# Gated cross-attention and feed-forward, two layers: queries projected between two key halves, and a normalisation gathered in one place

## What was changed

In the first attention the unit X 1 moves from the fourth quarter to the end of the third, Q 0 moves between K (0, 0) and K (0, 1), and places of later units move with them; OT 1 moves from slot 6 to slot 4. The high part of the context is rounded by ScalarE in two halves, at other points of the walk, and the low part by VectorE no longer waits for all of it and stands ahead of the low parts of slot 4j + 2. The second normalised half of the input moves from (2, 6) to (2, 5). In the second attention both halves are normalised at (2, 2), where the second was at (2, 3).

```diff
-                 ("X", 0, far)],
-                [("K", (0, 0), far), ("X", 1, far), ("K", (0, 1), far), ("Q", 0, far), ("K", (1, 0), far),
+                 ("X", 0, far), ("X", 1, far)],
+                [("K", (0, 0), far), ("Q", 0, far), ("K", (0, 1), far), ("K", (1, 0), far),
                  ("Q", 1, far)])[q]
...
-        {("K", (2, 0)): (0, 0), ("OT", 0): (2, 2), ("K", (2, 1)): (2, 4), ("OT", 1): (6, 6), ("Q", 2): (6, 6),
+        {("K", (2, 0)): (0, 0), ("OT", 0): (2, 2), ("K", (2, 1)): (2, 4), ("OT", 1): (4, 4), ("Q", 2): (6, 6),
          ("OP", 0): (8, 10), ("OP", 1): (12, 14)},
         {("K", (3, 0)): (0, 0), ("K", (3, 1)): (2, 2), ("Q", 3): (4, 4), ("M", 0): (6, 6), ("V", 4): (6, 8),
-         ("V", 5): (10, 12), ("X", 0): (14, 14)},
-        {("K", (0, 0)): (0, 2), ("X", 1): (4, 4), ("K", (0, 1)): (6, 6), ("Q", 0): (8, 8), ("K", (1, 0)): (10, 12),
-         ("Q", 1): (14, 14)})
+         ("V", 5): (10, 12), ("X", 0): (12, 12), ("X", 1): (14, 14)},
+        {("K", (0, 0)): (0, 2), ("Q", 0): (4, 4), ("K", (0, 1)): (6, 6), ("K", (1, 0)): (8, 10),
+         ("Q", 1): (12, 14)})
...
-            def split_ctx(b, kh, after):
+            def split_ctx(b, kh, after, parts=(0, 1)):
...
-                act.wait_ge(ctx_in, (b.index * 2 + kh + 1) * 16)
-                if b.number != 0:
-
-                    act.wait_ge(parts_saved[kh], b.index * 16)
-                nc.scalar.activation(chl[:, 0, :, kh * MK:(kh + 1) * MK], c32[:, :, :], ACT.Copy).then_inc(ctx_hi, 1)
+                if parts[0] == 0:
+                    act.wait_ge(ctx_in, (b.index * 2 + kh + 1) * 16)
+                    if b.number != 0:
+
+                        act.wait_ge(parts_saved[kh], b.index * 16)
+                for n in parts:
+                    chunks = slice(n * KC // 2, (n + 1) * KC // 2)
+                    nc.scalar.activation(chl[:, 0, chunks, kh * MK:(kh + 1) * MK], c32[:, chunks, :],
+                                         ACT.Copy).then_inc(ctx_hi, 1)
...
                     if stacked and unit[:2] == ("K", (KC - 1, 1)) and (b + 2).exists():
-                        split_ctx(b + 2, 0, None)
-                    if stacked and q == 2 and unit[:2] == ("X", 0):
-                        split_ctx(b + 2, 1, None)
+                        split_ctx(b + 2, 0, None, (0,))
+                    if stacked and q == 2 and unit[:2] == ("X", 1):
+                        split_ctx(b + 2, 1, None, (0,))
...
                     if b.exists():
                         exponentials(b, q * HC + j)
+                    if stacked and (q, j) in ((2, 1), (3, 0)) and (b + 2).exists():
+                        split_ctx(b + 2, q - 2, None, (1,))
...
-                dve.wait_ge(ctx_hi, b.index * 2 + kh + 1)
+                dve.wait_ge(ctx_hi, b.index * 4 + kh * 2 + 2)
...
-                if c == 0:
-                    dve.wait_ge(ctx_hi, b.index * 2 + kh + 1)
+                if c % 2 == 0:
+                    dve.wait_ge(ctx_hi, b.index * 4 + kh * 2 + c // 2 + 1)
...
                         maximum(b + 1, h, 1)
+                    next_context(2 * j + 1)
                     if stacked:
                         for unit in slots[4 * j + 2]:
                             unit_step(unit)
-                    next_context(2 * j + 1)
...
-            NORMALISED = {(2, 4): [0], (2, 6): [1]} if stacked else {(2, 2): [0], (2, 3): [1]}
+            NORMALISED = {(2, 4): [0], (2, 5): [1]} if stacked else {(2, 2): [0, 1]}
```

## The computation

```python
def xattn0(xn, ctx):            # 16 heads of 32
    q, k, v = xn @ Wq.T, ctx @ Wk.T, ctx @ Wv.T          # split into heads
    attn = softmax(q @ k.T / sqrt(32))
    return (attn @ v) @ Wo.T

x = x + tanh(g_xattn[0]) * xattn0(layernorm(x), ctx)     # first attention, tag a0
x = x + tanh(g_ffn[0])   * bit_ffn(layernorm(x))
x = x + tanh(g_xattn[1]) * xattn1(layernorm(x), ctx, mask)   # second attention, tag a1: 8 heads of 64, masked
x = x + tanh(g_ffn[1])   * fp4_ffn(layernorm(x))
```

## The kernel as it stood

| what | value |
|---|---|
| median of 3 runs | 2224.13 us (2219.16 to 2231.52) |
| profiled execution, its own time | 2225.15 us |
| its span | 2223.4 us |
| TensorE matmuls busy | 1949.8 us (88%) |
| VectorE busy | 1488.3 us (67%) |
| ScalarE busy | 948.1 us (43%) |
| GpSimd busy | 1201.5 us (54%) |
| mean granted TensorE clock | 0.944 |

### Profiler output for the unedited kernel

One profiled execution on the slowest core, in us unless ns is written; L12 is line 12 of the kernel. 1 busy time (PEld: TensorE's weight loads), 2 busy tenths in 40 slices (PEclk: granted clock), 3 DMA queues, 4 the chain that ended last, 5 costly groups with the idle time before them and its releaser, 6 DMA issues. The chain is left out here.

```text
span 2223.4 us, 42254 instructions
## 1 busy us (share of the span) xinstructions
PE 1949.8 (88%) x15208; PEld 1376.2 (62%) x15208; DVE 1488.3 (67%) x2752; ACT 948.1 (43%) x1289; POOL 1201.5 (54%) x1470
## 2 busy tenths in 40 slices
PE   5798898898897478989678999999999977899997
PEld 3466676676676377777445666666666664455553
DVE  4776776776765479898444666666666546898973
ACT  3276666666667573333132434344344443111111
POOL 4175766766655453232321467577576422787763
PEclk9899999999997589999888999999999988999998
DMA  7454444344330321111163344444444521011100
GB/s 205 103 128 110 103 121 118 103 115 119 101 95 22 126 75 34 41 33 33 53 196 93 92 133 145 126 133 145 136 131 129 178 62 38 24 33 38 33 24 29
DMA packets 184011, 208.67 MB, mean 94 GB/s; under 512 B 61480, under 2 KB 145704, under 8 KB 183336
## 3 DMA queue, kind: packets, MB, share of 16 engines
q1 hardware_dynamic: 183848, 206.46, 32.8%
HBM read 138.61 MB, written 67.53 MB: 93 GB/s over the span
## 5 line engine op out<-in xcount | busy, mean ns | idle before, releaser
L709 POOL TENSOR_TENSOR a_p_hl<-a_p,a_p_hl 125x448 bf16<-125x448 f32 x540 | 564.9, 1048 | 500.9 <-ACT a_p_hl L842 472.7
L1008 DVE TENSOR_REDUCE a_nm<-a_psum 112x1 f32<-112x750 f32 x256 | 237.3, 934 | 127.7 <-PE a_psum L1262 126.2
L832 ACT ACTIVATE a_p<-a_psum 125x1344 f32<-125x1344 f32 x192 | 247.8, 1291 | 149.2 <-PE a_psum L1242 137.9
L842 ACT ACTIVATE a_p_hl<-a_p 125x1344 bf16<-125x1344 f32 x192 | 254.1, 1323 | 97.3 <-PE a_psum L1280 93.3
L1280 PEld LDWEIGHTS a_psum<-a_v_st,a_p_hl 125*128 125x128 bf16 x4608 | 179.9, 99 | 39.4 <-issue 18.9
L1280 PE MATMUL a_psum<-a_v_st,a_p_hl 125*128 125x65 bf16 (+2 forms) x4608 | 191.3, 196 | 10.3 <-POOL a_p_hl L709 4.1
L1913 PE MATMUL f_conv<-f_u,f_taps 128*128 128x224 f32 x768 | 161.3, 360 | 22.3 <-DVE f_u L1765 21.4
L1152 PE MATMUL a_psum<-a_chl,a_w 128*128 128x375 bf16 x768 | 147.2, 339 | 30.9 <-DVE a_w L899 15.5
L1262 PE MATMUL a_psum<-a_k_st,a_q_st 96*112 96x375 bf16 x512 | 131.1, 343 | 42.3 <-DVE a_nm L1008 25.1
L1913 PEld LDWEIGHTS f_conv<-f_u,f_taps 128*128 128x128 f32 x768 | 141.7, 191 | 31.8 <-DVE f_u L1765 27.1
L1152 PE MATMUL a_psum<-a_chl,kept_w 128*128 128x375 bf16 x768 | 137.5, 332 | 23.8 <-DVE kept_w L899 17.9
(11 more groups left out here) (251 smaller groups left out, 4057.8 us busy)
## 6 DMA issues: line engine op xcount, KB each, us to landing
a_k<-a_k_tmp SPq DMA_DIRECT2D x64, 375.0 KB, 3.0
a_k_st<-a_k SPq DMA_DIRECT2D x96, 187.5 KB, 3.3
kept_k<-a_k SPq DMA_DIRECT2D x96, 187.5 KB, 3.4
a_c<-in_ctx_t SPq DMA_DIRECT2D x16, 750.0 KB, 5.8
ctx_parts<-a_chl SPq DMA_DIRECT2D x16, 750.0 KB, 9.6
a_chl<-ctx_parts SPq DMA_DIRECT2D x16, 750.0 KB, 6.1
a_q_st<-a_q SPq DMA_DIRECT2D x192, 56.0 KB, 2.2
rounded<-a_fw SPq DMA_DIRECT2D x24, 352.0 KB, 3.8
```

Of the source, the lines that this page charges most:

```text
L709: ins = nc.gpsimd.tensor_tensor(p_hl[0:MC, h % 2, 1, cols], p32[0:MC, h % 2, cols], p_hl[0:MC, h % 2, 0, cols], ALU.subtract)
L832: nc.scalar.activation(p32[0:MC, par, :].rearrange("p (b n) -> p b n", b=3), st[0:MC, :, 0:2 * S], ACT.Exp, scale=scale).then_inc(exp_done, 1)
L842: nc.scalar.activation(p_hl[0:MC, par, 0, :], p32[0:MC, par, :], ACT.Copy).then_inc(phi_done, 1)
L1008: ins = nc.vector.tensor_reduce(out, sm_[0:HALF, 0:2, 0:MK], AX.XY, ALU.max, negate=True)
```

## On the chip

The edit saved 2.4% of the run time.

| what | before | after |
|---|---|---|
| median | 2227.41 us (4 runs, 2219.16 to 2231.52) | 2173.36 us (4 runs, 2169.75 to 2177.55) |
| ratio | | 0.9756, 95% interval 0.9728 to 0.9784 |
| span of the profiled execution | 2223.4 us | 2168.0 us |
| mean granted TensorE clock | 0.944 | 0.953 |

The change takes 54 us off, 2.4%.

What follows compares the result with a forecast made beforehand. The prediction took TensorE to bound both attentions: four shortened waits give 36 us at most, less 12 us given back, net about 24 us, from 2224 to 2200 us, with a range of 2188 to 2215 us.

Steps and rivals of the forecast that it cites:

- The seam: First attention, next row's scores waiting for queries: sending queries ahead of the second key half gains 14 of 16.6 us.
- The margin of the keys: First attention: the second key half now lands last, its margin thin, so only 14 of 16.6 us counted.
- The feared way to the other side: Later key half misses the seam, extra scalar piece delays GpSimd: 2.5 us more per row, about 2235 us; slower by over 0.5%: 0.03.
- The context split: First attention, second key half waiting 11.4 us for the split: earlier vector pieces and halved scalar piece gain 10 us.
- The second turned output: First attention, output projection waiting 12.4 us: second turn one head earlier gains half, 6 us, as its bank may wait.
- The second attention: Input transposes wait 7.1 us for the second normalised half; normalising both before the last maximum gains 6 us.
- What would be given back: Third quarter: longer VectorE queue where TensorE awaits maxima, plus the next wait behind each removed one, cost 12 us.

## Looking back

### Why the prediction was right in its direction and wrong in its size

The measured gain is 54 us, 0.9756 (0.9728 to 0.9784), and its main cause is the seam of the first attention, the place where the scores of the next row of the batch wait for that row's queries and keys to land. Put into the kernel before, the new place of the input's turn alone measured nothing (ratio 0.9997); with the queries of the next row also projected and sent ahead of the second key half the kernel went from 2233.0 to 2206.8 us, 26 us; with that one part taken out of the changed kernel the ratio went back from 0.9756 to 0.9876 (0.9838 to 0.9915, clear of the first), 1.2% or 27 us. It is about half of the gain. The three other parts are worth 0.45% (context split), 0.48% (second turned output) and 0.34% (normalising in the second attention) by their ratios when undone; each of these three intervals overlaps that of the whole change, so their sizes rest on one trace each: 7 us, 13 us and 5.5 us in the rows that they act on. The four ratios add up to 2.5%, the whole change has 2.4%.

**The step that failed: a wait was priced at its own length.** The prediction summed the waits of TensorE (36 us at most, less 12 us given back) and took the work between them as fixed. Its net of 24 us was to be waits alone. The waits fell by 32 us: from 68.7 to 44.3 us in the first attention and from 11.9 to 4.1 us in five rows of the second. The work between the waits took another 23 us less, and the sum had no term for it. So of the 31 us that it missed, some 8 are waits and 23 are work.

In the first six of the eight rows of the batch (rows 0 to 5) the work took 8.3 us less. There TensorE fell to its lower clock (granted 0.5, 1.2 GHz) six times before and once after, five times of these six behind a wait at the seam; each fall costs 1.7 us, 8.5 us for five. With the queries alone put back behind the second key half there were seven falls, and 8.2 us of the work came back. With the queries alone moved ahead in the kernel before, the work fell by 9.4 us, with 5 falls for 11. In the second attention two falls more in the trace before are 3.4 of the 3.7 us of work. The number of falls differs between executions (the kernel before ran at a mean granted clock of 0.937 to 0.949, the changed one at 0.949 to 0.953), so these sizes are good to a few us. The cost could be read in the trace before the change: the two score matmuls behind the wait of 3.72 us took 0.80 us, those behind a wait of 2.32 us took 0.53 us.

In rows 6 and 7, the last of the first attention, the work took 10.7 us less while the waits grew by 2.7 us, so 8.0 us were gained. The clock is at its lower level for long stretches there in both kernels: its granted mean from 620 to 744 us was 0.79 before, and 0.87 from 598 to 702 us after. But the clock does not set the length of these rows. In the four traces that have the second turned output in its new place the clock lost in them ranges from 13.1 to 21.8 us (length times one less the granted clock), and their length only from 102.9 to 104.3 us, as slower work there is met by shorter waits. In a trace with the turn in its old place 17.6 us are lost and the rows take 108.7 us. So most of the 8 us goes with the place of the turn; with the turn alone put back, 6.5 us of them were gone.

**The seam: mechanism right, size too small.** Sending the queries first was to give 14 of the 16.6 us for which the scores waited for them. The wait for the queries went altogether, 6.2 us of waits for the keys stand in its place, and the clock behind it gave 8 to 9 us more.

**The margin of the keys: right in the main.** The second key half was to land last, with 9 us between its last product and the seam and so a thin margin; the scores then wait 0.2 to 1.4 us for it at five of six seams and 2.4 us at one. The feared way to the other side, in which they miss the seam by more than the queries did, did not occur. Its price was added up wrong: 2.5 us in six rows are 15 us, which makes 2239 us and not 2235.

**The context split: mechanism right, 10 us close to what was found.** With it undone the wait came back with 10.4 us, and rows 0 to 5 grew by 7.3 us, as two other waits went in exchange. What was not seen is that the vector pieces of the split themselves became shorter. Before, the last two stood beside GpSimd's subtraction; the two engines' rows of the kernel before:

```profile
338.06 4.63 POOL L709 TENSOR_TENSOR a_p_hl<-a_p,a_p_hl 125x448 bf16<-125x448 f32 x4 [1.58 <-ACT a_p_hl L842]
```

```profile
338.86 1.94 DVE L949 TENSOR_TENSOR a_chl<-a_c,a_chl 128x375 bf16<-128x375 f32 x2
```

After, they come while GpSimd is idle, and take 1.01 us:

```profile
327.36 1.01 DVE L955 TENSOR_TENSOR a_chl<-a_c,a_chl 128x375 bf16<-128x375 f32 x2
...
328.62 1.03 POOL L709 TENSOR_TENSOR a_p_hl<-a_p,a_p_hl 125x448 bf16<-125x448 f32 x1 [3.03 <-PE a_psum L1286]
```

Over 48 pieces (100 to 620 us) the mean fell from 695 to 597 ns, with the shortest at 530 ns in both. All that took over 650 ns, 10 before and 5 after, overlap an instruction of GpSimd, and none of the 8 and 12 that overlap none is longer than 551 ns. Yet 24 and 25 of them that lie wholly beside GpSimd's work took 0.53 to 0.55 us as well, so its company alone does not make a piece long, and no run varied it by itself. The Trainium skill, "SBUF — State Buffer", section "SBUF: two separate sides", says that a vector instruction with two inputs in SBUF and a GpSimd instruction that reads SBUF hold a shared pair of ports one at a time, for a whole instruction; the pieces of up to 1.38 us beside a median of 0.54 us agree with it; the short ones that lie wholly beside a GpSimd instruction do not, as far as the rough spans of GpSimd can be trusted.

**The second turned output: half right.** It was to give 6 us. The new wait of 0.7 us for the first turn came in six rows, as was said, and rows 0 to 5 gave 6.5 us. What was missed is the end of the first attention: with the turn back at slot 6 rows 6 and 7 take 109.4 us instead of 102.9, and the same holds in all eight traces (108.6 to 110.9 with slot 6, 102.9 to 104.3 with slot 4). In the last row the time from the first turn to the first projection is 7.0 to 7.2 us with slot 6, with a wait of 2.9 to 3.4 us for the second turned output, and 3.7 to 3.9 us with slot 4. That is 3 of the 6.5 us; what makes up the rest was not tested. The prediction priced this wait by rows in the steady state, at 1.50 us.

**The second attention: right.** 6 us were forecast; with the edit undone its five rows took 410.4 us instead of 404.9, and the wait of 7.1 us for the second normalised half came back. The median of that run, 3.4 us above that of the changed kernel, is within the spread. The trace of the kernel before has 6 us more in these rows, of which 3.4 us are the two falls of the clock named above; what brings them is open.

**What would be given back: wrong in where it came.** 12 us were taken off for a longer queue on VectorE and the next wait behind each that was removed. The wait for the maxima, which was to grow, fell from 15.4 to 9.5 us. New waits did come, 19.8 us in all (6.2 for keys, 5.7 and 3.9 for banks, 4.0 for the turn), against some 44 us that went, so the net of the waits was 24 us in the first attention, where 18 were forecast. The allowance was of the right kind but too large, and with no term for the clock on the other side it made the miss worse.

### What to carry to other kernels

When TensorE is the bound and runs close to full, price a wait of over 2 us at its length and the slow work behind it: here 1.7 us behind nearly every wait at the seam of 2.4 to 3.7 us, about half as much again or more. Look at the first matmuls behind a wait in the timeline, or at the granted clock there, before you sum. Price the last rows of a stage from their own waits, as the same wait was 1.5 us in the steady rows here and 3.4 us in the last one. And where a transfer is awaited at a seam, look at which of the pieces sent before it may go first: the order of two sends, with no work removed, was worth 26 us here.

### What the runs showed of the hardware that had not been expected

- At the seams of eight traces (after 150 us), 24 waits of TensorE of 1.7 us or less were followed by no fall of the clock; of 23 waits of 2.15 us or more 19 were followed by one (granted clock 0.79 or 0.81 over the next 8 us, and twice 0.61 to 0.62). Elsewhere the line is not so clean: three waits of 1.62 to 1.82 us for the context had a fall behind them. The Trainium skill, "TensorE: Matmul & The Clock Gate", section "HAM oscillation — how this bites in real kernels", tells of tiles that start at the low clock after each wait for a transfer; the seams of before agree with it, at 0.79 behind five of six waits.
- A fall moves to another wait when one is repaired: with the queries sent ahead and the context split left as before, no seam had one, but five rows had one at the wait of 1.6 to 2.4 us for the context. In the changed kernel with the context split put back, a wait of 2.19 us for the context and one of 2.28 us at a seam had none, so the length of the last wait alone does not decide.
- VectorE's subtraction of 128x375 f32 to bf16 took 530 ns at least and 1.38 us at most with the same operands; all that took over 650 ns overlapped GpSimd's work, but most that overlapped it took 0.55 us or less.
